# First layer's residual: ScalarE reads the output projection, GpSimd adds both halves in one operation

### What does this kernel compute?

```python
# layer 0: 8 heads of 32, keys = values = queries
q = x.T @ Wq.T
attn = softmax(masked(q_h @ q_h.T / sqrt(32)))
out = (attn @ q_h) @ Wo.T
x = x + out.T                      # the residual that the change is about
# layer 1: 16 heads of 16, own Wq, Wk, Wv, no output projection
att = softmax(masked(Q_h @ K_h.T / 4 + b))
x = x + (att @ V_h).T
```

### Which lines change?

VectorE no longer touches the output projection. ScalarE copies each half from `misc` into a new SBUF tile `o_sb` one step after it was issued, behind that step's exponent. GpSimd adds both halves to `resid` in one operation of 128 x 1024 at step 0 two batches on (step 16 of the first batch of layer 1 for the last one). The store of the result waits for that addition.

```diff
+        o_sb = sb("o_sb", [P, C, T])
+        resid_added = sem("resid_added")
             def store_x1(m):
-                sp.wait_ge(proj_read["O"], 2 * (m + 1))
+                sp.wait_ge(resid_added, m + 1)
                 sp.dma_start(x1[m].rearrange("(c p) t -> p c t", p=P), resid[:, :]).then_inc(x1_stored, 16)
# GpSimd
+            def add_resid(m):
+                pool.wait_ge(resid_loaded, 16 * (m + 1))
+                pool.wait_ge(proj_read["O"], 2 * (m + 1))
+                pool.tensor_tensor(resid[:, :], o_sb[:, :], resid[:, :], ALU.add).then_inc(resid_added, 1)
                     if s % 8 == 1 and gg >= 2:
                         scale(gg - 2)
+                    if 1 < m <= B and s == 0:
+                        add_resid(m - 2)
+                    if m == B and s == 16:
+                        add_resid(B - 1)
# ScalarE
-                if kind == "Q":
+                if kind == "O":
+                    if m > 0:
+                        act.wait_ge(resid_added, m)
+                    act.activation(o_sb[:, half], misc[:, :], ACT.Copy).then_inc(proj_read["O"], 1)
+                elif kind == "Q":
                     for kind, half, n in units_read_at(m, s):
-                        if kind != "O":
-                            read_unit(kind, half, n)
+                        read_unit(kind, half, n)
# VectorE
-            def add_resid(half, m):
-                dve.wait_ge(resid_loaded, 16 * (m + 1))
-                dve.wait_ge(proj_full["O"], 2 * m + half + 1)
-                dve.tensor_tensor(resid[:, half], misc[:, :], resid[:, half], ALU.add).then_inc(proj_read["O"], 1)
-                    for kind, half, n in units_read_at(m, s):
-                        if kind == "O":
-                            add_resid(half, n)
-                    if s == 0 and m > 0:
-                        for kind, half, n, piece, pieces in units_at(m - 1, 8 * groups(m - 1) - 1):
-                            if kind == "O":
-                                add_resid(half, n)
```

### Where does the old version spend its time?

The page is one execution under the profiler, slowest core; times in us unless marked ns, Lnnn a source line. Parts: engine busy times, 40 slices in busy tenths (PEclk is TensorE's granted clock), DMA queues, the critical chain, the costliest instruction groups (busy, mean ns, idle before and its releaser), DMA issues.

```text
span 1609.4 us, 22305 instructions
## 1 busy us (share of the span) xinstructions
PE 1381.3 (86%) x7616; PEld 602.3 (37%) x7616; DVE 1254.0 (78%) x1329; ACT 957.2 (59%) x1089; POOL 752.2 (47%) x524
## 2 busy tenths in 40 slices
PE   3788888988888889988999899889898989899874
PEld 2444444444444444433333333333333333333321
DVE  5698888888888888887777777768777777787780
ACT  2265555555555555546677666667677666677663
POOL 7455555555555554652444254334534453444222
PEclk9799999999999999999999999999999999999997
DMA  6334444444444444433433443343344334433402
GB/s 192 112 112 143 143 143 143 144 143 143 143 144 141 145 137 129 120 97 121 129 106 112 141 127 106 113 127 109 110 137 126 104 115 127 128 106 99 135 25 68
DMA packets 157297, 199.00 MB, mean 124 GB/s; under 512 B 62496, under 2 KB 63904, under 8 KB 157120
## 3 DMA queue, kind: packets, MB, share of 16 engines
q1 hardware_dynamic: 130752, 194.43, 39.6%
q10 hardware_dynamic: 26432, 3.15, 1.3%
HBM read 76.42 MB, written 19.66 MB: 60 GB/s over the span
## 4 chain that ended last, share of the span: by engine, by line
PE 58%; DMA 12%; DVE 9%; issue 9%; ACT 7%; SPq 2%; POOL 1%; ACTq 0%; POOLq 0%; DVEq 0%
PE ctx_bank L819 16%; PE pair L803 16%; PE misc L763 12%; PE pair L786 10%; DMA q_tile<-max_rows 8%; ACT probs L552 6%; DVE acc_y L660 4%; DVE row_max L637 3%; PE misc L829 2%; DVE resid L671 1%; DMA sums_flat<-ctx_sb 1%; DMA inv_rows<-inv_flat 1%; DMA inv_sum<-inv_rows 1%; SPq L256 1%; PE misc L749 1%
## 5 line engine op out<-in xcount | busy, mean ns | idle before, releaser
L552 ACT ACTIVATE probs<-pair 128x1024 f32<-128x1024 f32 x768 | 783.0, 1026 | 572.1 <-PE pair L803 544.4
L637 DVE TENSOR_REDUCE row_max<-pair 128x2 f32<-128x1024 f32 x768 | 926.9, 1214 | 234.3 <-PE pair L786 230.8
L803 PE MATMUL pair<-q_tile,k_tile 64*128 64x512 f32 (+1 forms) x1536 | 449.1, 482 | 49.8 <-DMA q_tile<-max_rows 42.7
L786 PE MATMUL pair<-k_tile,q_tile 64*128 64x512 f32 (+1 forms) x1536 | 382.4, 414 | 53.4 <-ACT probs L552 48.4
L819 PE MATMUL ctx_bank<-probs,v 128*32 128x512 f32 x3072 | 424.0, 625 | 4.5 <-ACT ctx_sb L561 2.7
L803 PEld LDWEIGHTS pair<-q_tile,k_tile 64*128 64x128 f32 (+1 forms) x1536 | 181.1, 189 | 495.0 <-issue 278.1
L442 POOL TENSOR_TENSOR ctx_sb<-ctx_sb,inv_sum 128x512 f32<-128x512 f32 x64 | 82.0, 1282 | 423.9 <-DMA inv_sum<-inv_rows 423.9
L786 PEld LDWEIGHTS pair<-k_tile,q_tile 64*128 64x128 f32 (+1 forms) x1536 | 196.9, 191 | 119.2 <-ACT probs L552 81.2
L660 DVE TENSOR_TENSOR acc_y<-acc_y,probs 128x1024 f32<-128x1024 f32 x128 | 221.2, 1728 | 1.1 <-POOL acc_y L431 1.1
L431 POOL TENSOR_TENSOR acc_y<-probs 128x1024 f32<-128x1024 f32 x64 | 151.1, 2385 | 39.2 <-PE misc L829 27.5
L440 POOL TENSOR_TENSOR context<-ctx_sb,inv_sum 128x512 f32<-128x512 f32 x32 | 40.9, 1280 | 202.4 <-issue 157.9
(11 more groups left out here) (62 smaller groups left out, 998.2 us busy)
## 6 DMA issues: line engine op xcount, KB each, us to landing
q_tile<-hi_q SPq DMA_DIRECT2D x96, 256.0 KB
k_tile<-hi_k SPq DMA_DIRECT2D x96, 256.0 KB
inv_sum<-inv_rows SPq DMA_DIRECT2D x96, 256.0 KB
q_tile<-lo_q SPq DMA_DIRECT2D x48, 256.0 KB
k_tile<-lo_k SPq DMA_DIRECT2D x48, 256.0 KB
x_tile<-in_x SPq DMA_DIRECT2D x16, 512.0 KB, 5.2
mask_b<-in_mask SPq DMA_DIRECT2D x32, 256.0 KB, 5.9
k_tile<-hi_q SPq DMA_DIRECT2D x32, 256.0 KB
```

The costliest lines, as they stand in the source:

```text
L552: act.activation(probs[:, t % RING], pair[t_tenancy(t) % 3][:, :], ACT.Exp, scale=SCALE[layer(m)]).then_inc(exp_done, 1)
L637: dve.tensor_reduce(dst, pair[s_tenancy(t) % 3][:, :], AX.X, ALU.max).then_inc(reduce_done, 1)
L786: done = pe.matmul(bank[:, j], q_tile[rows, par, slot, c * P:(c + 1) * P], k_tile[rows, par, slot], start=True, stop=True)
L803: done = pe.matmul(bank[:, j], k_tile[rows, par, slot, c * P:(c + 1) * P], q_tile[rows, par, slot], start=True, stop=True)
```

### How long did it take before?

| | us |
|---|---|
| median of 3 runs (lowest, highest) | 1598.73 (1595.11, 1607.25) |
| the profiled execution's own time; its span | 1611.17; 1609.4 |
| TensorE (PE) busy, 7616 matmuls | 1381.3 (86%) |
| VectorE (DVE) busy, 1329 instructions | 1254.0 (78%) |
| ScalarE (ACT) busy, 1089 instructions | 957.2 (59%) |
| GpSimd (POOL) busy, 524 instructions | 752.2 (47%) |
| stretch 150 to 700 us (layer 0), 550 us: PE / DVE / ACT / POOL busy | 489.10 / 473.05 / 299.66 / 299.45 |
| stretch 800 to 1600 us (layer 1), 800 us: PE / DVE / ACT / POOL busy | 701.83 / 590.29 / 538.12 / 323.37 |

### What was predicted before the run?

Layer 0 was taken as bound by VectorE around steps 13 to 16 and TensorE's ring elsewhere, coupled by `misc`. 1.36 + 1.3 - 0.7 = about 1.9 us a batch, 16 batches, 31 us: 1568 us, range 1548 to 1590 us.

### Faster or slower?

Run time went down by 1.6%.

| | before | after |
|---|---|---|
| median us (lowest, highest; runs) | 1602.99 (1595.11, 1608.63; 4) | 1576.05 (1572.06, 1584.41; 4) |
| ratio to before, 95% interval | | 0.9843 (0.9806 to 0.9879) |
| profiled execution: time; span | 1611.17; 1609.4 | 1575.6; 1573.8 |
| 150 to 700 us: PE / DVE / ACT / POOL busy | 489.10 / 473.05 / 299.66 / 299.45 | 500.52 / 493.10 / 328.15 / 363.44 |
| one batch of layer 0, us | 41.04 | 38.39 |

The kernel became 27 us faster, 1.6%. The batch time is the distance of the first O half of the first and the fourteenth batch, divided by 13: (662.83 - 129.29) / 13 before and (627.99 - 128.97) / 13 after. Those 13 batches are 34.5 us of the 35.6 us between the two spans; the part behind the first O half of the sixteenth batch, nearly all of it layer 1, took 867.7 us before and 865.1 us after.

A forecast was written before the change was run, and what follows sets the result against it.

The forecast's parts named there:

- The bank: Bank `misc`, layer 0: TensorE waits 4.4 us a batch for VectorE's residual add; 1.3 us counted through VectorE's score waits.
- VectorE's relief: VectorE, around steps 13 to 16 of layer 0's batches: two additions of 0.68 us removed, 1.36 us a batch gained.
- GpSimd's price: Before the context scaling: GpSimd's 2.4 us addition slows VectorE's sums beside it, 0.7 us a batch lost.
- The other side: Layer 0: GpSimd's 2.4 us fall wholly on VectorE's sums, 1.0 us a batch lost, 1615 us; chance of over 1% slower 0.06.
- the ring of scores: TensorE's ring, said to hold layer 0 outside steps 13 to 16; setting the pace instead of `misc` in the 1615 us case.

### Why was the prediction right, and which of its terms were not?

The main cause of the measured 1.6% is that the PSUM bank through which the output projection passes comes free earlier, since ScalarE reads it right behind its exponent while VectorE stood behind a maximum and a sum. TensorE had waited 59.4 us for that read between 150 and 700 us; after the change it waits for none of it. Two runs show that the release of the bank suffices to make the gain and to undo it: with VectorE's additions merely moved to the front of their step and the residual loaded earlier, no work taken from any engine, the ratio to the kernel before was 0.9718 (0.9664 to 0.9772); with the changed kernel's bank held until VectorE's next maximum the ratio was 1.0128 (1.0084 to 1.0171), though VectorE kept its relief (the bank was then held longer than before the change, 68.8 us of waits against 59.4). A third run shows that not every wait counts: with the bank held only to the end of VectorE's sum TensorE waited 32.6 us and the gain stayed whole (0.9825). The Trainium skill's page "Perfetto Trace Analysis", section "Matmuls", asks that independent matmul groups rotate through several PSUM banks so that the reading of one overlaps the next; the 59.4 us are the waits that one shared bank gave here, and no run rotates banks.

Point by point:

- **The time.** Forecast 1568 us, a gain of 31 us from 1599; measured 27 us, from 1603 to 1576. Direction and size hold; the shares behind them do not, and that the sum came so near is luck.
- **The bank.** The prediction said that TensorE's 4.4 us of waiting a batch would not all come back, and took 1.3 us a batch for it through VectorE's waits for scores. This is the term that was most undersized. In the changed kernel these waits fell from 5.5 to 3.1 us a batch (73.6 us in 13.4 batches, 44.1 us in 14.3), and the early release by order, with the residual loaded earlier, gave 2.8%, which is 45 us of 1596, or 2.8 us a batch.
- **VectorE's relief.** The prediction put all of the 1.36 us a batch on the path. This step failed. In the kernel that frees the bank early by order alone, cutting VectorE's additions to 8 columns changed the ratio from 0.9718 to 0.9704, inside the intervals, where its full price would have been 1.2%; VectorE's waits for TensorE (for the half in the bank and for scores) grew from 34.9 to 49.3 us between 150 and 700 us. VectorE was busy through the join of two batches, but most of the lead that it gains there it waits off. A smaller gain, up to some 12 us, is not excluded, and the relief was not taken away in the changed kernel itself.
- **GpSimd's price.** Forecast 2.4 us of GpSimd's time and 0.7 us a batch lost. The addition took 3.26 us, because it and VectorE's operations keep each other out; with GpSimd's addition cut to 8 columns of each half the ratio was 0.9796 against 0.9843, about 0.5% or 7 us, near the forecast 11 us but within the error. The loss did not fall mainly on the big sums (1727 to 1790 ns), as was said, but on the two small operations that split the maximum (399 and 213 ns to 534 and 505 ns; with GpSimd's addition cut they fell back to 175 and 347 ns, the sums only to 1747 ns).
- **The other side.** The way to 1615 us supposed that GpSimd's 2.4 us would slow VectorE's sums by as much a batch, and that the ring of scores and not the bank sets the pace. The eight sums of a batch grew by 63 ns each, 0.5 us in all, and holding the bank longer cost the whole gain and more.

So the relief counted too high and the bank too low cancelled, and the sum came out near the measurement. How waiting turns into time is not linear: with the bank held only to the end of VectorE's sum, TensorE waited 32.6 us and the ratio stayed at 0.9825; with 68.8 us the gain was gone. Those two differ most in the wait before the transposes, 6.0 and 27.4 us (27.9 before the change).

The prediction had no term for TensorE's clock, and the traces show one at just that place. Before the change the wait ahead of the transposes was followed, in nine of the 13 batches of that stretch, by some 4 us in which the granted clock fell to about half, and the matmuls there were part of the chain that ended last (start, duration; the first two pieces at the lower clock, the last two at full clock):

```profile
432.37 1.87 PE ctx_bank L819 x8
434.24 1.15 PE pair L803 x2
...
438.06 1.00 PE ctx_bank L819 x8
439.06 0.66 PE pair L803 x2
```

So one such stretch lengthened these two pieces by some 1.4 us (1.87 + 1.15 against 1.00 + 0.66). Between 150 and 700 us the chain holds nine of these slow groups of `ctx_bank` before the change and seven with the bank held longest, but none in the changed kernel and none with the bank held to the sum's end. In the changed kernel the chain goes through VectorE at this place, with the two small operations at the length that GpSimd's neighbours give them:

```profile
450.41 1.11 DVE max_split L659
...
451.55 1.21 DVE max_split L661
```

That fits both the gain of the early release and the price of GpSimd's addition. How much of the 27 us came through the clock stays open: no run held the bank before the transposes alone, or changed the clock without the waits.

Open also: the changed kernel stays 1.3% above the one that only reorders (0.9843 and 0.9718, on different chips); GpSimd's addition explains about 0.5% of it, the rest was not isolated.

### What carries over to other kernels?

When several products share one PSUM bank, look first at where its reader stands in that engine's program: moving the read in front of the step's long operations, and its other input's load ahead of it, gave more than moving the work to two other engines. Work taken from an engine that is busy 91% of a stretch (501 of 550 us here) can be worth little or nothing if it then waits for the same partner; compare busy time and waiting time of the stretch, since the one may simply turn into the other. A hold that is put in to test a wait should be as long as the wait it replaces and in the same places, and its trace must say so: here one hold was shorter and the other longer. And a trace in which a batch takes longer holds fewer batches in the same stretch, so totals are compared per batch.

### What did the runs show of the hardware that was not expected?

A tiny operation can pay for a whole neighbour: VectorE's subtraction of 128 x 16 takes 0.17 us alone, and 1.20 us with GpSimd's scaling of 1.27 us beside it; in the kernel with the additions first and the residual loaded early one took 2.28 us, beside a GpSimd sum of some 2.3 us. In both the price went by the neighbour's length, not by its own.

TensorE's granted clock fell to half after a short rest. In the kernel before, the columns being the stretch, PE, PEld, DVE, ACT and POOL busy, granted clock, DMA share and GB/s:

```profile
426.00:428.00 2.00, 1.90 (x12) 0.67 (x4) 2.00 (x2) 0.89 (x2) 1.92 (x2) 1.00 0.05 4
428.00:430.00 2.00, 0.00 (x0) 0.00 (x0) 2.00 (x2) 0.49 (x1) 0.97 (x1) 1.00 0.36 95
430.00:432.00 2.00, 1.29 (x8) 1.06 (x8) 2.00 (x4) 0.14 (x1) 0.00 (x0) 1.00 0.87 210
432.00:434.00 2.00, 2.00 (x10) 0.20 (x8) 2.00 (x2) 0.88 (x1) 0.33 (x1) 0.51 1.04 322
434.00:436.00 2.00, 2.00 (x12) 1.29 (x12) 1.35 (x5) 1.64 (x2) 0.95 (x1) 0.63 0.92 340
```

TensorE had stood idle for 2.80 us, waiting for the bank; some 2 us after it resumed, the clock was at 0.51, near 1.2 of 2.4 GHz, and eight matmuls into `ctx_bank` took 1.94 us instead of 1.07. Over 150 to 700 us the granted clock was 0.96 before, 0.98 after, and 0.95 with the bank held longest, which looks small. But read in steps of 1 us, the clock was below 0.9 in 12 stretches before the change, 7 after it, 4 with the bank held to the sum's end and 16 with it held longest. One minus the granted clock, added up over the steps, gives 20.5, 11.2, 6.8 and 27.3 us, or 1.5, 0.8, 0.5 and 2.1 us a batch; that is an estimate of what the lower clock took from TensorE, and how much of it the kernel's time felt is open.
